# Decoder layer pair on eight cores: half of x3 ahead to the first scores, down product and quantisation by halves, turned scores in three banks

## The chip, the cores and the metric

The kernel runs on the 8 cores of one Trainium2 chip. Each batch row of 512 tokens is shared by two cores, which repeat the recurrent layer and the quantised feed-forward for all 512 tokens and take half of the tokens each (256) from the second attention layer on. The metric is the device time in microseconds of the slowest core. Nothing is exchanged between cores.

## The reference

Six residual steps, each followed by a layer norm over 128 channels:

- x1: a selective state-space layer (scan over tokens);
- x2: a strided convolution over old tokens, written into a memory of 512 places together with the context;
- x3: a feed-forward with 8-bit rounding, `down(silu(gate(x)) * up(x))`, where each product first rounds its input per token (`round(x * 127 / max|x|)`) and weights are -1, 0 or 1 times a scale; inner width 512;
- x4: causal attention over 512 tokens, 16 heads of 8 channels;
- x5: attention to 32 context tokens, 16 heads;
- x6: a shared expert plus the top 2 of 8 experts, inner width 512.

```python
gate = silu(bitlinear(x, w_gate)); up = bitlinear(x, w_up)
x3 = layernorm(x + bitlinear(gate * up, w_down))
weight = softmax(where(causal, q @ k.T * scale, -inf)); x4 = layernorm(x3 + (weight @ v) @ W_proj.T)
```

## The kernel before

Each engine has one instruction stream written out by hand, and the streams meet at semaphores. Tokens lie on 128 partitions, four tiles of 128 tokens (`halves` are tiles 0, 1 and 2, 3). Weights and constants arrive by DMA in the first 37 us and stay on the chip; two stores of the result end the program.

**The quantised feed-forward.** VectorE takes statistics of the residual sums, subtracts the mean (`centred`, L879), takes the row maximum (`cenmax`, L882), first for both halves; then for each half it multiplies by GpSimd's power (`rstd`), takes the reciprocal and writes the scaled, rounded tile `xqf` (L896). TensorE turns the two tiles of a half (L1290), ScalarE copies them (`turned_input`), TensorE makes gate and up products (`gate_up`, L1284 and L1285), ScalarE applies Silu (`gated`), VectorE multiplies gate by up into `hid` (L904), takes the maxima (L908) and scales by their reciprocals (L913) one half after the other. ScalarE finishes the rounding of tiles 0 to 2 (`turned_hidden`), VectorE that of tile 3 (L916). TensorE turns each tile (L1305), ScalarE copies it, and when all four are turned the down products follow, four for each tile (L1320). Between the turns of tiles 1 and 2 TensorE makes two products of 512 columns for the cross attention, folded key weights (L1315), which ScalarE copies after the hidden tiles. VectorE adds the residual (L922), takes statistics of both halves, then applies the norm to both (L763), giving x3. TensorE turns a half of x3 (`turn_half`, L1346), ScalarE copies it, and the products of keys and queries of the tokens of the first half follow (L1328), with the turn of the second half of x3 between the two groups of heads.

`keep_warm(n, bank)` (L1104) issues n products of 512 columns on constants, whose result nobody reads.

**The attention.** Eight steps n: four quads of heads g for the first 128 own tokens (u = 0, 256 keys), then the same for the others (u = 1, 512 keys). A step has four row groups i of 32 partitions, one for each head pair. For every step

- `fill` (L1375) makes the row scores of group i, in a "place", a bank of PSUM; VectorE takes the causal row maximum (`row_maxima`, L943, a pass and a read of the accumulator);
- `maxima` (L1384) turns the four maxima, after some warming products in the same bank (L1382), and VectorE adds them to the queries (`with_maxima`, L953);
- `turned` (L1397) makes the turned scores, keys by tokens, for two groups at a time, each group in a bank of its own (banks 4 to 7); ScalarE takes their exponent (`exponents`, two groups in one activation), GpSimd clears the dead entries of the diagonal blocks (`mask_diagonals`, L473);
- `weigh` (L1428) multiplies by the values.

`beside(n, pair)` issues two fills of a later step and the turned scores of step n for the other pair of row groups. The list `PLACES` (L49 to L67) says in which order the results that pass through a place follow each other: row scores `s`, maxima `m`, second-half keys `K`, queries `Q`, values `V`, and for the first 128 tokens the turns and products up to x5 (`pvT`, `attT`, `x4`, `x4T`, `cs`, `pT`, ...). Place p uses bank p % 3; `take` (L1333) waits until the place three earlier has been drained by VectorE or copied by ScalarE. The order of each engine's stream in this part (L688 on for ScalarE, L1026 on for VectorE, L1538 on for TensorE) is written out to fit this list. `warm_turned` and `warm_place` put warming products between the steps. The experts follow, from `expand(0)` on, about 45 us.

Of the kernel before, what the change touches and what calls it, by code (L numbers as in the profile page):

```python
# [16 lines left out]
P = 128  # L17
# [12 lines left out]
FF = 512  # L30
# [18 lines left out]
def attention_places():  # L49
# [20 lines left out]
PLACES = attention_places()  # L70
BY_ACT = {"K", "Q", "V", "attT", "x4T", "pT", "coT", "x5T"}
# [20 lines left out]
def exps_by(n):  # L92

    return 2 * (n + 1)

# [25 lines left out]
def decoder(nc, a, shapes, out):  # L121
    with ExitStack() as ctx:
# [201 lines left out]
        centred_ready, cenmax_ready = sem("centred_ready"), sem("cenmax_ready")  # L324
# [7 lines left out]
        hq_act, hq_dve = sem("hq_act"), sem("hq_dve")  # L332
# [32 lines left out]
        def place_bank(p):  # L365
            return bank[p % 3]
# [36 lines left out]
        def _(pool):  # L403
# [93 lines left out]
        def _(act):  # L497
# [94 lines left out]

            def turned_hidden(t):
                act.wait_ge(hq_magic, t + 1)
                do(hq[:, t], hid[:, t], ACT.Identity, bias=magic[:, 1:2]).then_inc(hq_act, 1)

# [11 lines left out]
            scaled_residual(0)  # L608
# [3 lines left out]
            gated(1)  # L612
            turned_input(1)
# [3 lines left out]
            gated(3)  # L617
            turned_hidden(0)
            turned_hidden(1)
            for t in range(NT):  # L620
                if t == 1:
                    turned_hidden(2)
                act.wait_ge(hT_ps, t + 1)
                do(hqT[:, t], tiles(bank[6 + t % 2][:].bitcast(BF16)[:, 0:FF]), ACT.Copy).then_inc(hT_sb, 1)
            act.preload_act_table(ACT.Exp)
            act.wait_ge(mq_ps, 2)
            do(mq, bank[4][:], ACT.Copy).then_inc(mq_sb, 1)
# [113 lines left out]
        def _(dve):  # L741
# [184 lines left out]
            for half in range(2):  # L926
                norm_apply(3, half, halves[half], lambda t: res3[:, t], x3)
# [867 lines left out]
```

## Time and profile before

| | us |
|---|---|
| median of 3 runs | 157.06 (156.92 to 157.28) |
| the profiled execution, device time | 158.13 |
| its span, slowest core (core 5) | 156.1 |
| spans of the other cores | 152.3 to 155.4 |
| the same, busy TensorE / VectorE / ScalarE / GpSimd | 136.7 / 83.5 / 70.3 / 44.1 |
| start of the first row scores (L1375) in it | 66.4 |
| start of the experts (L1524) in it | 110.6 |

The span is from the first to the last instruction of one core; the device time of the same execution is 2.0 us longer. Rows of the timeline are instructions in order of time, neighbours of one kind merged: start, busy time, engine, line, operation, what is written and read, shapes, count, and in brackets how long the engine was idle before it and what released it. PE is TensorE's matmul, PEld its weight load, DVE VectorE, ACT ScalarE (all its activations have line L499, a helper), POOL GpSimd. One matmul of f32 operands leaves two records.

### The profile page before, as it was taken

To read this page: it belongs to the slowest core of one execution; us is meant where nothing else is said; L and a number is where in the kernel's file an instruction comes from. 1 tells how busy PE (TensorE), PEld (TensorE's weight loads), DVE (VectorE), ACT (ScalarE), POOL (GpSimd) and SP (SyncE) were. 2 spreads that over 40 slices of the span, in tenths; PEclk is the share of its full clock that TensorE was granted. 3 is DMA by queue.
4 is the path that set the end of the run, shared out by engine and by line. 5 is a ranking of instruction groups with operands and counts; after the bars stand their busy time and mean duration, and the time that the engine had idled before them with its cause. 6 is when DMAs were issued, how large, how long until landed. Compare 5 with 4: busy or idle time off the path is not lost.

```text
span 156.1 us, 3430 instructions; the slowest of 8 cores (152.3 to 156.1 us)
## 1 busy us (share of the span) xinstructions
PE 136.7 (88%) x1329; PEld 100.0 (64%) x1329; DVE 83.5 (54%) x286; ACT 70.3 (45%) x140; POOL 44.1 (28%) x65
## 2 busy tenths in 40 slices
PE   0398989999998688799999898999899998999990
PEld 0134546888743234666755766677698998899980
DVE  0056356879596996365356665932477413363122
ACT  3047674531784849424432433375333921333330
POOL 8504056401730001683333215133060001050001
PEclk9999999999999999999999999999999888899997
DMA  4899999970000000000000000000000000000000
GB/s 120 205 316 306 314 344 319 337 260 7 6 0 0 0 0 0 4 0 4 0 4 0 0 4 0 4 0 4 0 0 6 0 0 0 4 0 17 0 0 17
DMA packets 2657, 10.16 MB, mean 65 GB/s; under 512 B 433, under 2 KB 1105, under 8 KB 2258
## 3 DMA queue, kind: packets, MB, share of 16 engines
q1 hardware_dynamic: 2498, 9.69, 19.9%
q10 hardware_dynamic: 144, 0.26, 0.5%
q8 instruction: 10, 0.16, 0.4%
q14 instruction: 5, 0.04, 0.1%
HBM read 9.82 MB, written 0.13 MB: 64 GB/s over the span
## 4 chain that ended last, share of the span: by engine, by line
PE 55%; DVE 16%; issue 14%; ACT 6%; DMA 4%; POOL 2%; POOLq 0%; DVEq 0%; ACTq 0%
PE bank L1375 7%; PE bank L1524 5%; PE bank L1397 5%; PE bank L1534 5%; PE bank L1328 4%; DMA w_in<-in_w_in 4%; PE bank L1109 3%; PE bank L1138 2%; PE bank L1428 2%; DVE hid_mem L904 2%; DVE stats L752 2%; DVE hmax L908 2%; PE bank L1476 1%; PE bank L1462 1%; PE bank L1186 1%
## 5 line engine op out<-in xcount | busy, mean ns | idle before, releaser
L499 ACT ACTIVATE level_mem<-bank 128x512 f32<-128x512 f32 (+2 forms) x30 | 12.6, 435 | 28.0 <-PE bank L1524 24.0
L423 POOL TENSOR_TENSOR rstd<-var,minus_half 128x2 f32<-128x2 f32 (+1 forms) x12 | 7.5, 627 | 60.2 <-DVE var L757 56.8
L943 DVE CUSTOM_DVE_ANT_0 level_mem<-bank,s_pack_sel 128x256 bf16<-128x256 f32 (+1 forms) x32 | 16.6, 555 | 14.0 <-PE bank L1375 13.9
L499 ACT ACTIVATE decay_mem<-bank 128x384 f32<-128x384 f32 (+2 forms) x20 | 13.7, 683 | 21.6 <-PE bank L1397 19.6
L1534 PE MATMUL bank<-experts,level_mem 128*128 128x128 f32 x144 | 20.1, 286 | 0.8 <-ACT level_mem L499 0.6
L1524 PE MATMUL bank<-x5T,experts 128*128 128x128 f32 x144 | 20.2, 286 | 0.1
L1534 PEld LDWEIGHTS bank<-experts,level_mem 128*128 128x128 f32 x144 | 18.5, 200 | 1.9 <-ACT level_mem L499 1.0
L1524 PEld LDWEIGHTS bank<-x5T,experts 128*128 128x128 f32 x144 | 18.4, 200 | 0.3 <-issue 0.3
L473 POOL TENSOR_TENSOR decay_mem<-decay_mem,s_pack_sel 128x256 int32<-128x256 int32 x16 | 11.6, 726 | 21.5 <-ACT decay_mem L499 21.5
L1375 PE MATMUL bank<-chan_mem 32*128 32x256 f32 (+1 forms) x64 | 16.5, 533 | 0.5 <-DVE smax L943 0.2
L1397 PE MATMUL bank<-conv_mem,chan_mem 32*128 32x128 f32 (+1 forms) x192 | 14.1, 278 | 0.1
L1104 PE MATMUL bank<-warm 128*128 128x512 bf16 x53 | 13.1, 379 | 0.0
L1397 PEld LDWEIGHTS bank<-conv_mem,chan_mem 32*128 32x128 f32 x192 | 12.0, 186 | 1.5 <-DVE conv_mem L953 1.0
L1109 PE MATMUL bank<-xT,w_in 128*128 128x512 f32 x8 | 5.9, 902 | 6.6 <-DMA w_in<-in_w_in 6.6
L1019 DVE SCALAR_TENSOR_TENSOR hq_mem<-bank,gates,hq_mem 128x128 f32<-128x128 f32 x16 | 5.6, 349 | 10.6 <-PE bank L1534 10.5
L777 DVE SCALAR_TENSOR_TENSOR conv_mem<-bank,s_pack_conv,conv_mem 128x511 f32<-128x511 f32 (+2 forms) x6 | 4.4, 747 | 9.7 <-ACT conv_mem L499 9.6
L1375 PEld LDWEIGHTS bank<-chan_mem 32*128 32x128 f32 x64 | 6.3, 182 | 4.4 <-DVE smax L943 3.4
L1109 PEld LDWEIGHTS bank<-xT,w_in 128*128 128x128 f32 x8 | 2.3, 297 | 9.3 <-issue 9.3
L1104 PEld LDWEIGHTS bank<-warm 128*128 128x128 bf16 x53 | 5.0, 99 | 5.0
L438 POOL TENSOR_TENSOR decay_mem<-decay_mem,token_mem 128x512 f32<-128x512 f32 (+1 forms) x4 | 5.6, 1392 | 7.3 <-ACT decay_mem L499 7.3
L1428 PE MATMUL bank<-decay_mem,vpad 128*32 128x128 f32 (+1 forms) x192 | 5.8, 258 | 0.0
L478 POOL TENSOR_TENSOR gexp<-euler,glog 128x8 f32<-128x8 f32 x2 | 3.3, 1648 | 8.4 <-DVE glog L993 8.4
(248 smaller groups left out, 254.2 us busy)
## 6 DMA issues: line engine op xcount, KB each, us to landing
experts<-in_w SPq DMA_DIRECT2D x3, 1536.0 KB, 21.6
s_pack_cross<-in_pack_cross SPq DMA_DIRECT2D x1, 812.0 KB, 14.2
s_pack_ffn<-in_pack_ffn SPq DMA_DIRECT2D x1, 768.0 KB, 11.7
s_pack_lev<-in_pack_lev SPq DMA_DIRECT2D x1, 576.0 KB, 8.8
s_pack_mem<-in_pack_mem SPq DMA_DIRECT2D x1, 560.0 KB, 12.5
s_pack_att<-in_pack_att SPq DMA_DIRECT2D x1, 512.5 KB, 14.6
s_pack_out<-in_pack_out SPq DMA_DIRECT2D x1, 448.0 KB, 9.4
s_pack_bc<-in_pack_bc SPq DMA_DIRECT2D x1, 320.0 KB, 6.8
```

Of the source, the lines that this page charges most:

```text
L423: pool.tensor_tensor(rstd[:, k - 1, tt], var[:, k - 1, tt], minus_half[:, tt], ALU.pow).then_inc(rstd_ready[k - 1], 1)
L473: pool.tensor_tensor(bits, bits, live[:, None, None].broadcast_to([P, 2, 2, OWN]), ALU.mult).then_inc(live_pool, 1)
L499: return nc.scalar.activation(out_, in_, func, **kw)
L943: V.tensor_tensor_reduce(out=masked_scores[:, k % 4, 0:keys], in0=s_[:, 0:keys], in1=tri_q[:, T - keys:], scale=1.0, scalar=NEG, op0=ALU.a ...
L1104: mmul(bank[free][:], warm[:, 0:P], warm[:], start=True, stop=True)
L1109: mmul(bank[c][:], w_in[:, c * P:(c + 1) * P], xT[:], start=True, stop=True).then_inc(xz_ready, 1)
L1328: return mmul(dst, w, moving, start=True, stop=True)
L1375: mmul(take("s", g, u, i)[:, 0:keys], q1[group(i, GROUP), g // 2, g % 2, u * P:(u + 1) * P], kT[group(i, GROUP), g // 2, 0:keys], start=Tr ...
L1397: last = mmul(bank[4 + i][:, t * P:t * P + (u + 1) * P - first], kT[group(i, GROUP), g // 2, t * P:(t + 1) * P], q2[group(i, GROUP), g, fi ...
L1428: last = mmul(bank[3][32 * j:32 * j + 32, base + P - width:base + P], vpad[:, t, 4 * g + j], prob[:, n % 2, j, t * P:t * P + width], start ...
L1524: last = mmul(bank[4 + x % 3][:, c * P:(c + 1) * P], experts[:, e_, c * P:(c + 1) * P], x5T[:, u * P:(u + 1) * P], start=True, stop=True)
L1534: last = mmul(bank[(3, 7)[x % 2]][:, 0:P], act_h[:, x % 3, c], experts[:, e_, FF + c * P:FF + (c + 1) * P], start=c == 0, stop=c == FC - 1)
```

## The change

On VectorE the input quantisation runs by halves: all of tiles 0, 1 up to `xqf`, then tiles 2, 3; GpSimd's order follows (`rstd`, scale, `rstd`, scale), and ScalarE's first residual scaling moves behind `gated(1)`. In the hidden quantisation tile 1 is scaled by ScalarE (`rounded_hidden`), tile 3's last step too. The down products of tiles 0 and 1 stand ahead of the turns of tiles 2 and 3, and the folded products ahead of all turns, in banks 2 and 4; ScalarE's queue is copy 0, copy 1, folded copy 0, rounding 2 and 3, copy 2, copy 3, folded copy 1. The norm of x3's first half is applied before the second half's residual. The second half of x3 is turned in bank 6, behind the first three row scores; the Exp table load follows its copy.

In the attention the places use four banks (0, 1, 2, 7) up to `pT` and three after it; the turned scores of the groups go round three banks (4, 5, 6), with one exponent for each group. The maxima of step n + 1 are turned between the two `beside` of step n, and `with_maxima` stands right behind the second pair of row maxima. `pvT`, `attT` and `x4T` of the first tokens move to other gaps. Warming products: 18 to 13 and 5 to 3 in the quantisation, 4 to eleven among the hidden turns, 9 to 4 ahead of x3's turn; in the attention the counts are in the diff.

```diff
-    behind_maxima = {5: [("attT", 0)], 6: [("x4T", 0)]}
     behind_first_pair = {0: [("K", 0)], 1: [("K", 1)], 2: [("V", 0)], 5: [("x4", 0)], 6: [("cs", 0)]}
-    behind_second_pair = {0: [("Q", 0)], 1: [("Q", 1)], 4: [("pvT", 0)]}
-    places = scores(0, range(GROUPS)) + scores(1, (0, 1))
+    behind_maxima = {5: [("pvT", 0)]}
+    behind_second_pair = {0: [("Q", 0)], 1: [("Q", 1)], 4: [("attT", 0)], 5: [("x4T", 0)]}
+    places = scores(0, range(GROUPS)) + [("m", *steps[0])] + scores(1, (0, 1))
     for n in range(STEPS):
-        places += [("m", *steps[n]), *behind_maxima.get(n, []), *scores(n + 1, (2, 3)), *behind_first_pair.get(n, []),
-                   *scores(n + 2, (0, 1)), *behind_second_pair.get(n, [])]
+        places += scores(n + 1, (2, 3)) + behind_first_pair.get(n, [])
+        if n + 1 < STEPS:
+            places += [("m", *steps[n + 1])] + behind_maxima.get(n + 1, [])
+        places += scores(n + 2, (0, 1)) + behind_second_pair.get(n, [])
...
+TAIL = PLACES.index(("pT", 0))
+PLACE_BANKS = [(0, 1, 2, 7)[p % 4] for p in range(TAIL)] + [(0, 1, 2)[p % 3] for p in range(len(PLACES) - TAIL)]
+def turned_bank(n, i):
+    return 4 + (GROUPS * n + i) % 3
...
@@ GpSimd
             for half in range(2):
-                rstd_of(2, half, slice(2 * half, 2 * half + 2))
-            for half in range(2):
                 pair = slice(2 * half, 2 * half + 2)
+                rstd_of(2, half, pair)
...
-                    pool.wait_ge(exp_done, 2 * n + pair + 1)
+                    pool.wait_ge(exp_done, GROUPS * n + 2 * pair + 2)
@@ ScalarE
+            def rounded_hidden(t):
+                do(hid[:, t], hid[:, t], ACT.Identity, scale=hinv[:, t:t + 1], bias=magic[:, 0:1]).then_inc(hid_scaled, 1)
...
-            scaled_residual(0)
             turned_input(0)
             act.wait_ge(gsc_ready, 1)
             gated(0)
             gated(1)
+            scaled_residual(0)
             turned_input(1)
             scaled_residual(1)
             act.wait_ge(gsc_ready, 2)
             gated(2)
             gated(3)
+            act.wait_ge(hinv_ready, 1)
+            rounded_hidden(1)
             turned_hidden(0)
             turned_hidden(1)
...
+            copy_hidden(0)
+            copy_hidden(1)
+            copy_folded(0)
+            turned_hidden(2)
+            turned_hidden(3)
+            copy_hidden(2)
+            copy_hidden(3)
+            copy_folded(1)
+            copy_x3(0)
+            for a_ in range(2):
+                act.wait_ge(k_ps, a_ + 1)
+                do(kT[:, a_, 0:Q], bank[6 + a_][:, 0:Q], ACT.Identity, bias=k_bias[:, 0:1]).then_inc(k_sb, 1)
+                act.wait_ge(q_ps, a_ + 1)
+                do(q1[:, a_, :, 0:P], tiles(bank[4 + a_][:, 0:Q]), ACT.Copy).then_inc(q_sb, 1)
+            copy_x3(1)
             act.preload_act_table(ACT.Exp)
...
+                for i in (2 * pair, 2 * pair + 1):
+                    do(prob[:, n % 2, i, 0:width], bank[turned_bank(n, i)][:, 0:width], ACT.Exp,
+                       scale=SCORE_SCALE).then_inc(exp_done, 1)
@@ VectorE
-                for t in tt:
+                for t in ((0,), (2, 3))[half]:
                     V.tensor_scalar(hid[:, t], hid[:, t], hinv[:, t:t + 1], MAGIC, ALU.mult, ALU.add).then_inc(hq_magic, 1)
-                if half == 1:
-                    dve.wait_ge(hq_magic, NT)
-                    V.tensor_scalar(hq[:, 3], hid[:, 3], MAGIC, None, ALU.subtract).then_inc(hq_dve, 1)
...
                 norm_stats(3, halves[half], lambda t: res3[:, t])
-            for half in range(2):
                 norm_apply(3, half, halves[half], lambda t: res3[:, t], x3)
...
+            with_maxima(0, 0)
             pair_of_maxima(1, 0)
-            for n in range(5):
-                with_maxima(n % QUADS, n // QUADS)
+            for n in range(4):
                 pair_of_maxima(n + 1, 2)
+                with_maxima((n + 1) % QUADS, (n + 1) // QUADS)
                 pair_of_maxima(n + 2, 0)
@@ TensorE
-            keep_warm(18, 5)
+            keep_warm(13, 5)
...
-                keep_warm(5, 0)
+                keep_warm((5, 3)[half], 0)
...
+            pe.wait_ge(kv_blk, 1)
+            pe.wait_ge(g_act, NT)
+            for i, w in enumerate((c_q, c_bq)):
+                mmul(bank[2 + 2 * i][:], w[:], kblk[:].rearrange("p h k -> p (h k)"), start=True,
+                     stop=True).then_inc(mq_ps, 1)
+            turn_hidden(0)
+            keep_warm(3, 0)
+            turn_hidden(1)
+            keep_warm(2, 0)
+            down(0)
+            down(1)
+            pe.wait_ge(hid_ready, NT)
+            keep_warm(2, 5)
+            turn_hidden(2)
+            turn_hidden(3)
+            keep_warm(4, 5)
+            down(2)
+            down(3)
             arrived(pe, "pack_att")
-            keep_warm(9, 7)
+            keep_warm(4, 7)
...
-                if n >= 1:
-                    pe.wait_ge(exp_done, 2 * n - 1 + pair)
+                if n or pair:
+                    pe.wait_ge(exp_done, GROUPS * n + 2 * pair - 1)
...
             fill(0, 0, 1)
-            pe.wait_ge(x3T_sb, 2)
             fill(0, 0, 2)
+            turn_half(1)
             values_of(bank[3][:, Q:2 * Q], 0).then_inc(v_ps, 1)
+            pe.wait_ge(k_sb, 2)
             fill(0, 0, 3)
+            maxima(0, 2)
             fill(1, 0, 0)
             fill(1, 0, 1)
-            maxima(0, 1)
+            pe.wait_ge(x3T_sb, 2)
             beside(0, 0)
             keys_of(take("K", 0), 0, 1).then_inc(filled, 1)
+            maxima(1, 2)
             beside(0, 1)
...
-            maxima(4, 1)
-            warm_turned(4)
             beside(4, 0)
             weigh(3)
+            maxima(5, 1)
+            warm_place(1, "pvT", 0)
+            turn_weighed(0)
             beside(4, 1)
-            turn_weighed(0)
-            maxima(5, 1)
-            warm_place(2, "attT", 0)
+            warm_place(1, "attT", 0)
             turn_attention(0)
```

## Rows read from the trace of the kernel before

**Rows 1.** Page, shares of the chain that ended last.
```profile
PE 55%; DVE 16%; issue 14%; ACT 6%; DMA 4%; POOL 2%; POOLq 0%; DVEq 0%; ACTq 0%
```

**Rows 2.** Windows, traced core: stretch, length, busy us by engine, clock, DMA share, GB/s.
```profile
53.10:63.20 10.10, 7.55 (x52) 3.65 (x50) 8.43 (x28) 6.90 (x11) 0.94 (x2) 1.00 0.00 0
...
87.60:104.80 17.20, 15.88 (x225) 11.37 (x221) 10.93 (x33) 8.31 (x13) 5.40 (x8) 1.00 0.01 2
```

**Rows 3.** Timeline, 43 to 51: start us, us, engine line op out<-in xcount [idle before <-releaser].
```profile
43.18 4.06 PE L1104 MATMUL bank<-warm 128*128 128x512 bf16 x18
...
44.18 0.42 DVE L882 TENSOR_REDUCE cenmax<-centred 128x2 f32<-128x256 f32 x1
...
46.03 0.42 DVE L882 TENSOR_REDUCE cenmax<-centred 128x2 f32<-128x256 f32 x1
...
47.15 0.48 DVE L896 TENSOR_SCALAR xqf<-centred,ainv 128x128 f32<-128x128 f32 x2
...
48.05 0.48 ACT L499 ACTIVATE xqT<-bank,magic 128x256 bf16<-128x256 f32 x1 [1.58 <-PE bank L1290]
...
48.34 0.48 DVE L896 TENSOR_SCALAR xqf<-centred,ainv 128x128 f32<-128x128 f32 x2
...
50.08 1.41 DVE L904 SCALAR_TENSOR_TENSOR hid_mem<-bank,gsc,gact 128x512 f32<-128x512 f32 x2 [1.26 <-ACT gact L499]
```

**Rows 4.** Timeline, 53 to 67, all engines.
```profile
55.73 1.94 PE L1315 MATMUL bank<-kblk,s_pack_cross 128*128 128x512 f32 x4
...
56.94 0.88 DVE L913 TENSOR_SCALAR hid_mem<-hid_mem,hinv 128x512 f32<-128x512 f32 x2
57.46 0.72 ACT L499 ACTIVATE hq_mem<-hid_mem,magic 128x512 bf16<-128x512 f32 x1 [2.01 <-DVE hid_mem L913]
57.85 0.43 DVE L916 TENSOR_SCALAR hq_mem<-hid_mem 128x512 bf16<-128x512 f32 x1
58.09 1.74 ACT L499 ACTIVATE hq_mem<-bank 128x512 bf16<-128x512 bf16 x3
...
59.03 1.25 PE L1320 MATMUL bank<-wdq,hq_mem 128*128 128x128 bf16 x16
59.74 0.61 DVE L922 SCALAR_TENSOR_TENSOR xqf<-bank,dsc,x 128x128 f32<-128x128 f32 x2 [1.31 <-issue]
...
61.43 0.69 POOL L423 TENSOR_TENSOR rstd<-var,minus_half 128x2 f32<-128x2 f32 x1 [13.24 <-DVE var L757]
...
62.79 0.60 DVE L763 TENSOR_SCALAR x<-xqf,mv,rstd 128x128 f32<-128x128 f32 x2
...
63.27 0.49 PE L1346 MATMUL bank<-s_pack_bc,x 128*128 128x128 f32 x2 [1.05 <-DVE x L763]
...
66.41 0.71 PE L1375 MATMUL bank<-chan_mem 32*128 32x256 f32 x6
```

**Rows 5.** Timeline, 85 to 89, TensorE's rows of step 4.
```profile
85.27 1.30 PE L1375 MATMUL bank<-chan_mem 32*128 32x512 f32 x3
...
87.12 0.54 PE L1428 MATMUL bank<-decay_mem,vpad 128*32 128x64 f32 x16
...
87.59 0.70 PE L1375 MATMUL bank<-chan_mem 32*128 32x512 f32 x2
...
88.65 0.44 PE L1436 MATMUL bank<-s_pack_bc,mix_mem 128*128 128x128 f32 x2
```

**Rows 6.** Timeline, 76 to 78: the maxima's turn, the sum, the turned scores.
```profile
76.90 0.27 PE L1384 MATMUL bank<-s_pack_bc,smax 128*128 128x128 f32 x1
...
77.28 0.29 DVE L953 TENSOR_TENSOR conv_mem<-chan_mem,bank 128x128 f32<-128x128 f32 x1 [0.32 <-PE bank L1384]
...
77.62 0.66 PE L1397 MATMUL bank<-conv_mem,chan_mem 32*128 32x128 f32 x8
```

**Rows 7.** Groups by form, 60 to 107, ScalarE: busy us, mean ns | idle before.
```profile
L499 ACT ACTIVATE decay_mem<-bank 128x896 f32<-128x896 f32 x8 | 7.3, 918 | 9.3 <-PE bank L1397 9.3
L499 ACT ACTIVATE decay_mem<-bank 128x384 f32<-128x384 f32 x8 | 3.9, 491 | 10.2 <-PE bank L1397 10.2
```

More of the change, by code:

```diff
@@ L70, with place_before @@
 PLACES = attention_places()
+TAIL = PLACES.index(("pT", 0))
+PLACE_BANKS = [(0, 1, 2, 7)[p % 4] for p in range(TAIL)] + [(0, 1, 2)[p % 3] for p in range(len(PLACES) - TAIL)]
+def place_before(p):
+    same = [k for k in range(p) if PLACE_BANKS[k] == PLACE_BANKS[p]]
+    return PLACES[same[-1]] if same else None
 BY_ACT = {"K", "Q", "V", "attT", "x4T", "pT", "coT", "x5T"}
@@ L658, in exponents @@
                 width = FIRST if n < QUADS else LATER
-                do(prob[:, n % 2, 2 * pair:2 * pair + 2, 0:width], banks[:, 4 + 2 * pair:6 + 2 * pair, 0:width], ACT.Exp,
-                   scale=SCORE_SCALE).then_inc(exp_done, 1)
+                for i in (2 * pair, 2 * pair + 1):
+                    do(prob[:, n % 2, i, 0:width], bank[turned_bank(n, i)][:, 0:width], ACT.Exp,
+                       scale=SCORE_SCALE).then_inc(exp_done, 1)
             def copy_keys(a_):
@@ L881, in _ @@
                 dve.wait_ge(centred_ready, 2 * half + 2)
-                V.tensor_reduce(cenmax[:, 2 * half:2 * half + 2], centred[:, 2 * half:2 * half + 2], AX.X, ALU.max,
-                                apply_absolute_value=True).then_inc(cenmax_ready, 1)
-            for half in range(2):
-                tt = halves[half]
-                pair = slice(2 * half, 2 * half + 2)
-                dve.wait_ge(cenmax_ready, half + 1)
+                chain(V.tensor_reduce(cenmax[:, pair], centred[:, pair], AX.X, ALU.max, apply_absolute_value=True))
                 dve.wait_ge(rstd_ready[1], half + 1)
@@ L923, in _ @@
                                                   scalar=dsc[:, t:t + 1], in1=x2[:, t], op0=ALU.mult, op1=ALU.add)
-                chain(last)
+                last.then_inc(down_taken, 1)
+                dve.wait_ge(down_taken, half + 1)
                 norm_stats(3, halves[half], lambda t: res3[:, t])
-            for half in range(2):
                 norm_apply(3, half, halves[half], lambda t: res3[:, t], x3)
@@ L1307, in _, with down @@
                 last.then_inc(hT_ps, 1)
-                if t == 0:
-                    keep_warm(4, 0)
-                elif t == 1:
-                    pe.wait_ge(kv_blk, 1)
-                    pe.wait_ge(hid_ready, NT)
-                    for i, w in enumerate((c_q, c_bq)):
-                        mmul(bank[4 + i][:], w[:], kblk[:].rearrange("p h k -> p (h k)"), start=True,
-                             stop=True).then_inc(mq_ps, 1)
-            for t in range(NT):
+            def down(t):
                 pe.wait_ge(hT_sb, t + 1)
@@ L1345, in turn_half @@
                     pe.wait_ge(x_ready[2], 2 * half + k + 1)
-                    last = turn(bank[3 - half][:, k * P:(k + 1) * P], x3[:, 2 * half + k], ident[:])
+                    last = turn(bank[(3, 6)[half]][:, k * P:(k + 1) * P], x3[:, 2 * half + k], ident[:])
                 last.then_inc(x3T_ps, 1)
@@ L1396, in turned @@
                     for i in (2 * pair, 2 * pair + 1):
-                        last = mmul(bank[4 + i][:, t * P:t * P + (u + 1) * P - first],
+                        last = mmul(bank[turned_bank(n, i)][:, t * P:t * P + (u + 1) * P - first],
                                     kT[group(i, GROUP), g // 2, t * P:(t + 1) * P],
@@ L1597, in _ @@
             weigh(5)
+            maxima(7, 1)
             beside(6, 1)
-            maxima(7, 0)
             warm_place(4, "pT", 0)
```

96 lines of the change are left out of this document (47 added, 49 removed).

## The prediction

> **What bounds the kernel now.** I read the page first: the chain that ended last runs 55% of the span through TensorE and 16% through VectorE [rows 1]. Then the stretches of the windows view. In the quantised feed-forward (53.1 to 63.2) TensorE is busy 7.55 of 10.1 us, much of it warming products on constants, and VectorE 8.43; in the late half of the attention (87.6 to 104.8) TensorE is busy 15.9 of 17.2 us and VectorE 10.9 [rows 2]. So there are two regimes: ahead of 63.27 one chain of small steps over VectorE, ScalarE and GpSimd, TensorE mostly waiting or warming; behind 66.41 TensorE's hand-written order. The timeline shows both. The change touches 43 to 105 us of the traced core; what stands before and behind only moves with it. No DMA is added or moved and SP's queue is as before.
>
> **Input quantisation.** VectorE now finishes tiles 0, 1 before it starts tiles 2, 3. From the maximum to the scaled pass is 1.12 us (46.03 to 47.15), so the first half's pass comes at 44.18 + 1.12 = 45.3 in place of 47.15 [rows 3]. TensorE is not there: 18 warming products of 4.06 us become 13, 0.226 us each, so it is free at 43.18 + 2.9 = 46.1. From the first pass at 47.15 to ScalarE's copy at 48.05 is 0.9, half of it the passes and half the turns; so the copy is at 46.1 + 0.45 = 46.55, 1.5 us earlier. VectorE still ends the second half's pass at 48.34 + 0.48 = 48.8, the work in front of it being the same. So the first product gate times up, which waited until 50.08, starts at 48.8: **1.25 us** earlier. ScalarE's residual scaling now sits between two gates and the second input copy, 0.7 us in front of that copy; it is hidden as long as that copy comes about 1.3 us before its old place, since the next half of VectorE is then not waiting. GpSimd computes scale products between its two powers; each has more than 1 us of room.
>
> **Hidden quantisation.** VectorE loses one scaling pass of the first pair (half of such a pair's 0.88 us) to ScalarE, so the second pair's pass, at 56.94, comes 1.25 + 0.44 = 1.7 us earlier, at 55.25 [rows 4]. ScalarE takes that pass (at most 0.7 us, as its 128x512 row at 57.46) in time in which tile 0's input is ready; it delays tile 1 only. The two folded products go ahead of the first turn: 1.94 us of TensorE by the row at 55.73, in what was a wait, so the first turn starts near 54.05 and its copy near 54.5. Down products of tiles 0 and 1 then end at 56.25. In ScalarE's queue the two copies (0.58 each by the row at 58.09) and one folded copy now stand ahead of tile 2's rounding: it goes at 56.45, not 57.46, a gain of 1.0 only of the 1.7; tile 3's goes at 57.1 on ScalarE, not at 57.85 on VectorE. Turns, copies and the last two down products follow as before, four warming products covering the copies, and TensorE ends them at 59.4, against 60.1 (59.03 plus 1.25, less the drain).
>
> **x3's first half.** VectorE's residual of tiles 0, 1 moves from 59.74 to 56.5 [rows 4]. To GpSimd's power is 1.69 us (61.43), that takes 0.69, and the applying pass is next: 2.4 us in all with the pickup, so x3's first two tiles stand at 58.9 to 59.5 instead of from 62.79. The second residual queues behind that pass and behind the down products, so from 59.7, and its x3 at 62.1 to 62.7. TensorE, with four warming products after 59.4, starts the turn at 60.3, not 63.27: 3.0 us. From the turn to the first row scores was 3.14 us (66.41), with the second half's turn in between; that leaves the path, about 0.35. First scores at 63.05: **3.35 us earlier**. The second half is turned behind three score products, at 63.7; x3 is then 1.0 us old, and if that cover went, TensorE would wait in front of all later scores. The Exp table load moves behind the second copy; the first exponent has over 1 us of room.
>
> **Attention.** Two things change sides.
> Gain: a pair of row-score products and a pair of turned-score products use different row groups and overlap when both are ready. Step 4's second pair does: 87.59 to 88.65, 1.06 us. Its first pair does not, because the scores wait for a bank (of three) and the turned ones for VectorE's sum: 85.27 to 87.12, 1.85 us [rows 5]. Five of the eight first pairs (steps 1, 2, 3, 4, 6) are stretched like this, together by 3.0 us. With four banks, and the sum taken right behind the second pair of maxima, all five should overlap.
> Loss: four warming products more on balance, 0.9 us. And VectorE's sum now stands in line, with nothing between: from the turn of the maxima to the sum to the turned scores is 76.90, 77.28, 77.62, 0.72 us [rows 6]. Half of that is covered by the next scores; I charge 0.36 in each of the four steps of double width, 1.45. Three banks for the turned scores make a step wait for the third exponent of the step before; and each exponent is split in two. The rows at 896 and 384 columns give 0.83 ns a column and a fixed 0.17 us, so 16 more cost ScalarE 2.7 us, of which the wait exposes two in a row of late steps, 0.3 [rows 7].
> Sum: 3.0 - 0.9 - 1.45 - 0.3 = **0.35 us** gained. Bounds: 3.0 gained if no charge falls on the path; 5.2 lost if the whole 0.72 stands in line in eight steps (5.8), the warming too (0.9), and only half of the 3.0 comes back. I stand between them, nearer the gain, because step 4's second pair already runs in the new manner, in 1.06.
>
> The Trainium skill speaks against splitting (ScalarE: Activation LUTs, Rules for kernel authors): about 0.3 us for each ACTIVATE beside 0.83 ns an element. The slope agrees with the trace, the fixed part is 0.17 here; by the page the 16 would be 4.8 us of ScalarE, and all of it on the path would leave 1.1 us of slowdown, an estimate.
>
> **Sum.** -3.35 - 0.35 = -3.7 us. The profiled execution took 158.13 us (span 156.1, 2.0 around it), so 154.4 for it; the median of the runs shown is 157.06, 1.07 lower, so 153.4. I take **153.4 us**.
>
> **Rivals.**
> A, the attention's hop (slower). The sum between the maxima's turn and the next scores becomes the loop that sets each step, and the banks don't help. It decides from 3.35 / 8 = 0.42 us a step; the full 0.72 in eight steps is 5.8, so 157.06 - 3.35 + 5.8 = 159.5; with the worse bound above (5.2 in all) 158.9. For it: VectorE has work left in every step and its order loses the pair that hid the hop. Against: TensorE, not VectorE, is full there [rows 2]. Price taken 158.9, chance 0.07.
> B, ScalarE's split on the path: three banks and 32 single exponents add 2.7 us in line: 157.06 - 3.7 + 2.7 = 156.1. ScalarE is free for half of the stretch, against it. Chance 0.13, of which 0.05 ends within the noise (157.06 +- 0.3).
> C, the front gives only what the second half gives: ScalarE's queue (rounding, copies, folded copy) or the warmers hold x3's first half until its second half is near, which comes 1.6 us earlier. 157.06 - 1.6 - 0.35 = 155.1. Chance 0.12.
> D, the clock. TensorE was granted full clock (2.4 GHz) in both stretches [rows 2]. The change takes five warming products away at 43, two at 52 and five ahead of the x3 turn (between the hidden turns there are more, eleven for four). If the grant fell to the 1.2 GHz level for the ten microseconds, up to 7.55 us of products double, 3.85 slower in sum: 160.9. Its holes grow to 0.9 us at most by my times, and 53.1 to 63.2 has 2.5 us of holes already, at full clock. Chance 0.02. The Trainium skill has a rule that would bring it (TensorE: Matmul & The Clock Gate, Part 4): a transpose does not count as TensorE being busy in the way a product does. No row here shows a fall beside turns.
>
> **How the numbers follow.** The forecast, with 151.5 to 154.6 as its own reach, has 0.66; A 0.07, B 0.13, C 0.12, D 0.02. A measurement of this kernel can tell about 0.2%, 0.3 us, from no change. Faster: 0.66 + 0.12 + 0.08 = 0.86; within: 0.05; slower: 0.07 + 0.02 = 0.09. The range takes three quarters of the better attention bound (157.06 - 3.35 - 2.2 = 151.5) and reaches up to B's price: 151.5 to 156.0.
>
> **What would show it.** Right: the first input pass near 45.3 and the gate product near 48.8; the second pair's scaling near 55.3; the first residual near 56.5 and x3's turn near 60.3; the first scores near 63.0, with the maxima as many microseconds earlier; first pairs of 1.1 us in steps 3 and 4; the experts' first product 3.7 us earlier. Wrong: a gap ahead of the second x3 turn (C), more than 0.4 us of wait at every maxima turn (A), turned scores released by ScalarE's exponents (B), a granted clock below 1 between 45 and 66 (D). Were the first scores 3.3 us earlier and the experts' product not, the attention took it back. Times are of the traced core; its start shifts with the input's landing by some tenths.

## The result and the profile after

The changed kernel takes **152.82 us** (median of 4 runs, 152.31 to 153.34) against 157.16 us before (156.92 to 157.28): ratio 0.9726, 95% interval 0.969 to 0.9762, so 4.3 us faster. 153.4 was forecast. Medians, ranges and ratios here are of executions in the faster of two states that these programs show, so one execution each of experiments 7 and 9 and one of the kernel before in each set are left out.

The page's chain that ended last runs more through TensorE and less through VectorE than in [rows 1]:

```profile
PE 61%; issue 14%; ACT 9%; DVE 6%; DMA 4%; POOL 4%; POOLq 0%; DVEq 0%; ACTq 0%
```

The traced core is another one (core 0, span 150.6 us), and its clock of events stands 0.25 us later than the core of before (the warming products start at 43.43, not 43.18). The input quantisation answers to [rows 3]:

```profile
43.43 2.98 PE L1141 MATMUL bank<-warm 128*128 128x512 bf16 x13
...
44.43 0.42 DVE L924 TENSOR_REDUCE cenmax<-centred 128x2 f32<-128x256 f32 x1
...
45.68 0.48 DVE L932 TENSOR_SCALAR xqf<-centred,ainv 128x128 f32<-128x128 f32 x2
...
46.67 0.47 ACT L517 ACTIVATE xqT<-bank,magic 128x256 bf16<-128x256 f32 x1 [0.66 <-PE bank L1327]
...
48.84 0.48 DVE L932 TENSOR_SCALAR xqf<-centred,ainv 128x128 f32<-128x128 f32 x2
...
49.24 1.41 DVE L940 SCALAR_TENSOR_TENSOR hid_mem<-bank,gsc,gact 128x512 f32<-128x512 f32 x2
```

The first half's scaled pass is at 45.68, 1.25 us behind its maximum, where 1.12 was taken; ScalarE's copy comes at 46.67 and gate times up at 49.24. With the offset of 0.25 these are 46.4 and 49.0 (46.55 and 48.8 forecast). The rows that answer to [rows 4]:

```profile
52.27 0.81 ACT L517 ACTIVATE hid_mem<-hid_mem,magic,hinv 128x512 f32<-128x512 f32 x1
...
52.38 1.95 PE L1353 MATMUL bank<-kblk,s_pack_cross 128*128 128x512 f32 x4 [0.35 <-ACT gact L517]
...
55.70 0.88 DVE L950 TENSOR_SCALAR hid_mem<-hid_mem,hinv 128x512 f32<-128x512 f32 x2
...
56.44 1.33 ACT L517 ACTIVATE hq_mem<-hid_mem,magic 128x512 bf16<-128x512 f32 x2
...
56.75 0.61 DVE L956 SCALAR_TENSOR_TENSOR xqf<-bank,dsc,x 128x128 f32<-128x128 f32 x2
...
58.45 0.70 POOL L442 TENSOR_TENSOR rstd<-var,minus_half 128x2 f32<-128x2 f32 x1 [9.76 <-DVE var L797]
...
58.92 0.61 PE L1347 MATMUL bank<-wdq,hq_mem 128*128 128x128 bf16 x8
59.18 0.60 DVE L803 TENSOR_SCALAR x<-xqf,mv,rstd 128x128 f32<-128x128 f32 x2 [0.81 <-POOL rstd L442]
...
60.23 0.38 PE L1390 MATMUL bank<-s_pack_bc,x 128*128 128x128 f32 x2
...
62.12 0.60 DVE L803 TENSOR_SCALAR x<-xqf,mv,rstd 128x128 f32<-128x128 f32 x2 [0.81 <-POOL rstd L442]
...
63.03 0.71 PE L1418 MATMUL bank<-chan_mem 32*128 32x256 f32 x6
...
63.67 0.44 PE L1390 MATMUL bank<-s_pack_bc,x 128*128 128x128 f32 x2
```

ScalarE's work on tile 1 and the folded products run side by side at 52.3, in time that was a wait for TensorE (0.81 us ahead of the first hidden turn before). ScalarE's row at 52.27 is the scaling of tile 1 that VectorE gave up. The second pair's scaling is at 55.70, tile 2's rounding at 56.44, the first residual at 56.75, GpSimd's power at 58.45, x3's first half from 59.18. TensorE turns it at 60.23 and makes the first row scores at 63.03; the second half of x3 is there from 62.12 and is turned at 63.67. Each of these is within 0.35 us of its forecast once 0.25 is taken off; the turn of the first half is the farthest, 0.3 us early.

The stretch that answers to the first of [rows 2], moved by the offset, shows the holes filled: TensorE 9.53 busy of 10.1, at full clock.

```profile
53.30:63.40 10.10, 9.53 (x72) 5.94 (x71) 7.46 (x27) 7.39 (x15) 1.99 (x3) 1.00 0.01 2
```

Two stretches can be read on every core and do not depend on when its input landed, so I use them for all kernels from here on. Front: from the last product of x2 that reads x1 (L1267 before, L1304 now) to the first row scores. Attention: from there to the experts' first product. Each is the difference of the first starts of two lines: 42.45, 66.41 and 110.62 on the traced core of before, 42.70, 63.03 and 106.66 on that of the changed kernel. Over the eight cores of a profile they agree to 0.03 us except where said; the table has the medians of the eight.

| kernel | front | attention |
|---|---|---|
| before | 23.96 | 44.23 |
| changed | 20.34 | 43.63 |

So the front's stretch gave 3.6 us (3.35 forecast) and the attention's 0.6 (0.35 forecast), together 4.2 us of the result's 4.3. From the experts' first product to the end both kernels take 43.9 us. Only cores 4 and 5 of the profile before took 45.4, with a granted clock of 0.81 from 122 to 134; core 5 is the traced one, which is why the two spans, 156.1 and 150.6, differ by more than the gain.

In the attention two places show what did and what did not happen. Starts on TensorE of the changed kernel, answering to [rows 5]:

```profile
69.75 0.48 PE L1418 MATMUL bank<-chan_mem 32*128 32x256 f32 x2
...
70.41 0.70 PE L1373 MATMUL bank<-x3T,s_pack_att 128*128 128x256 f32 x2
...
75.84 0.70 PE L1418 MATMUL bank<-chan_mem 32*128 32x512 f32 x2
...
76.35 1.13 PE L1418 MATMUL bank<-chan_mem 32*128 32x512 f32 x6
...
77.67 0.66 PE L1440 MATMUL bank<-conv_mem,chan_mem 32*128 32x128 f32 x8 [0.19 <-ACT decay_mem L517]
...
78.69 0.54 PE L1471 MATMUL bank<-decay_mem,vpad 128*32 128x128 f32 x16 [0.37 <-POOL decay_mem L491]
```

Step 1's first pair (69.75) is followed by the key product at 70.41, 0.66 us later: overlapped. Step 3's is not. The row scores issued beside steps 2 and 3 run on from 75.84 and 76.35, and the turned scores of step 3 start only at 77.67. What they wait for is the third exponent of step 2, one of three banks, which starts at 77.19:

```profile
77.19 0.55 ACT L517 ACTIVATE decay_mem<-bank 128x192 f32<-128x192 f32 x2 [1.79 <-PE bank L1440]
```

The waits view, 60 to 106, gives the sums (engine and line waited, for whom: us, times, longest). Of the five waits put down to "issue" at L1440, the two ahead of 77.67 and 81.67, steps 3 and 4, are this one, 1.0 us each; the other three, 1.1 us together, come behind 95:

```profile
PEld bank L1440 <- issue: 3.1, 5, 1.0
...
PEld bank L1427 <- DVE smax L977: 1.5, 4, 0.5
```

The weight loads of the row scores by the two pages, before and changed:

```profile
L1375 PEld LDWEIGHTS bank<-chan_mem 32*128 32x128 f32 x64 | 6.3, 182 | 4.4 <-DVE smax L943 3.4
...
L1418 PEld LDWEIGHTS bank<-chan_mem 32*128 32x128 f32 x64 | 5.2, 183 | 2.6 <-issue 1.3
```

Before, they waited 3.4 us for VectorE's maxima; now no wait is put down to the maxima, but the turned scores wait 3.1 and the turn of the maxima 1.5. The exponents by form, answering to [rows 7]:

```profile
L517 ACT ACTIVATE decay_mem<-bank 128x448 f32<-128x448 f32 x16 | 7.8, 541 | 10.0 <-PE bank L1440 10.0
L517 ACT ACTIVATE decay_mem<-bank 128x192 f32<-128x192 f32 x16 | 4.4, 328 | 8.7 <-PE bank L1440 8.7
```

The slope is (541 - 328) / 256 = 0.83 ns a column and the fixed part 0.17 us, as worked out ahead; 12.2 us for 32 in place of 11.2 for 16, one more and not 2.7, since neighbours on ScalarE overlap in the record: two of 328 ns take 0.55 us at 77.19.

### The profile page after: what moved, and what is told of

It is laid out like the page before. It is cut to its first block, busy times and chain, and to the rows that moved or that the text cites. A ratio compares the mean times of both kernels' runs of the same rounds, so it can differ in the third digit from the quotient of the medians.

```text
span 150.6 us, 3436 instructions; the slowest of 8 cores (148.6 to 150.6 us)
## 1 busy us (share of the span) xinstructions
PE 131.3 (87%) x1318; PEld 96.5 (64%) x1328; DVE 83.2 (55%) x284; ACT 72.3 (48%) x158; POOL 44.2 (29%) x65
## 4 chain that ended last, share of the span: by engine, by line
PE 61%; issue 14%; ACT 9%; DVE 6%; DMA 4%; POOL 4%; POOLq 0%; DVEq 0%; ACTq 0%
PE bank L1440 7%; PE bank L1418 5%; PE bank L1146 4%; PE bank L1562 4%; PE bank L1141 4%; PE bank L1572 4%; DMA w_in<-in_w_in 4%; PE bank L1373 3%; ACT decay_mem L517 2%; PE bank L1175 2%; PE bank L1471 2%; POOL rstd L442 2%; PE bank L1425 1%; PE bank L1353 1%; PE bank L1519 1%
## 5 line engine op out<-in xcount | busy, mean ns | idle before, releaser
L517 ACT ACTIVATE decay_mem<-bank 128x192 f32<-128x192 f32 (+2 forms) x36 | 14.6, 452 | 20.8 <-PE bank L1440 18.8
L1572 PE MATMUL bank<-experts,level_mem 128*128 128x128 f32 x144 | 19.2, 277 | 1.0 <-ACT level_mem L517 0.8
L1562 PE MATMUL bank<-x5T,experts 128*128 128x128 f32 x144 | 19.2, 277 | 0.1
L1572 PEld LDWEIGHTS bank<-experts,level_mem 128*128 128x128 f32 x144 | 17.6, 192 | 1.9 <-ACT level_mem L517 1.0
L1562 PEld LDWEIGHTS bank<-x5T,experts 128*128 128x128 f32 x144 | 17.5, 192 | 0.3 <-issue 0.3
L1440 PE MATMUL bank<-conv_mem,chan_mem 32*128 32x128 f32 (+1 forms) x192 | 14.1, 277 | 0.6 <-ACT decay_mem L517 0.6
L1440 PEld LDWEIGHTS bank<-conv_mem,chan_mem 32*128 32x128 f32 x192 | 12.1, 186 | 3.1 <-issue 3.1
L1418 PE MATMUL bank<-chan_mem 32*128 32x256 f32 (+1 forms) x64 | 13.6, 531 | 0.0
L1141 PE MATMUL bank<-warm 128*128 128x512 bf16 x44 | 11.3, 379 | 0.2 <-issue 0.2
L1053 DVE SCALAR_TENSOR_TENSOR hq_mem<-bank,gates,hq_mem 128x128 f32<-128x128 f32 x16 | 5.6, 349 | 10.1 <-PE bank L1572 9.9
L1418 PEld LDWEIGHTS bank<-chan_mem 32*128 32x128 f32 x64 | 5.2, 183 | 2.6 <-issue 1.3
L1141 PEld LDWEIGHTS bank<-warm 128*128 128x128 bf16 x46 | 4.1, 98 | 3.6
L1471 PEld LDWEIGHTS bank<-decay_mem,vpad 128*32 128x32 f32 x192 | 4.3, 109 | 2.0 <-ACT decay_mem L517 1.1
```

The costliest lines, as they stand in the source:

```text
L517: return nc.scalar.activation(out_, in_, func, **kw)
L1141: mmul(bank[free][:], warm[:, 0:P], warm[:], start=True, stop=True)
L1418: mmul(take("s", g, u, i)[:, 0:keys], q1[group(i, GROUP), g // 2, g % 2, u * P:(u + 1) * P], kT[group(i, GROUP), g // 2, 0:keys], start=Tr ...
L1440: last = mmul(bank[turned_bank(n, i)][:, t * P:t * P + (u + 1) * P - first], kT[group(i, GROUP), g // 2, t * P:(t + 1) * P], q2[group(i, G ...
L1471: last = mmul(bank[3][32 * j:32 * j + 32, base + P - width:base + P], vpad[:, t, 4 * g + j], prob[:, n % 2, j, t * P:t * P + width], start ...
L1562: last = mmul(bank[4 + x % 3][:, c * P:(c + 1) * P], experts[:, e_, c * P:(c + 1) * P], x5T[:, u * P:(u + 1) * P], start=True, stop=True)
```

## The experiments

All were timed beside the kernel before on the same chip; its medians there were 157.3 us (experiments 1 to 4), 157.5 (6 to 9) and 157.5 (5 and 10 to 12). Medians of four runs carry some tenths of noise; the stretches carry some hundredths.

**1. The front alone.** The changed quantisation and x3, with the attention's order, places, banks and exponents as before (the code of each experiment is a part of its edit, against the changed kernel where nothing else is said):

```diff
-PLACE_BANKS = [(0, 1, 2, 7)[p % 4] for p in range(TAIL)] + [(0, 1, 2)[p % 3] for p in range(len(PLACES) - TAIL)]
...
+            return bank[p % 3]
...
-            maxima(0, 2)
...
+            maxima(0, 1)
             pe.wait_ge(x3T_sb, 2)
             beside(0, 0)
```

> The changed quantisation and the early first half of x3, with the attention's order, places and exponents as before. My theory, the two parts add up: the first row scores come 3.4 to 3.7 us earlier and the attention takes what it took, so 157.1 - 3.5 = 153.6 us. Rival, the early half of x3 pays only with the new order behind it (the second half, 1.6 us earlier, is what the old order waits for): 155.5 us. A second rival, the attention is worth as much as the front: 155.0 us.

Measured: 153.63 us, ratio 0.9798 (0.9754 to 0.9842); front 20.34, attention 43.88. The first theory holds for the front: x3's early half pays in full with the old attention behind it, and both rivals are out. But the attention did not take what it took: it is 0.35 us shorter than before with nothing of its own order or banks changed. The trace shows where: the first pair of step 1 takes 1.11 us (69.74 to 70.85) for 1.47 before (72.88 to 74.35), as VectorE's sum starts 0.38 us behind the start of the maxima's turn (69.54 to 69.92) in place of 0.74 (72.68 to 73.42). What held that sum back before is not known.

**2. The attention alone.** The quantisation as before, the attention as changed:

```diff
+            keep_warm(18, 5)
...
+            for t in range(NT):
                 pe.wait_ge(hT_sb, t + 1)
...
+            turn_half(1)
```

> The quantisation as before, with the attention's new order, four place banks, three turned banks and single exponents. My theory: 0.35 to 0.5 us faster than before, 156.7 us; from the first row scores to the experts 43.7 us in place of 44.2. Rival, the attention carries half of the gain: 155.0 us. Rival, the single exponents and the hop cost more than the overlap gives when nothing in front has changed: 157.6 us.

Measured: 156.77 us, ratio 0.9965 (0.9933 to 0.9996); front 23.95, attention 43.45. So 0.8 us of the attention's stretch, where 0.5 was expected. The two parts do not quite add up. Taken alone they give 4.0 us (3.6 in the front, 0.35 in the attention) and 0.8; together they give 4.2. Behind the new front the attention's own edits are worth 0.25 us.

**3. The old banks under the new order**, and **4. the same with single exponents**:

```diff
+PLACE_BANKS = [p % 3 for p in range(len(PLACES))]
...
 def turned_bank(n, i):
-    return 4 + (GROUPS * n + i) % 3
+    return 4 + i
```

(in 3 the exponent takes two groups again, as before the change).

> The changed kernel with the banks of before: three for the places, four for the turned scores, one exponent for two groups; the new order of the steps stays. If the fourth place bank carries the attention's gain: 1 us slower than the changed kernel, 153.8 us, first pairs of the steps stretched by the wait for a bank. Rival, what four place banks give is lost again to three turned banks (the trace of after shows waits for the exponent of 1.0 and 0.7 us in steps 3 and 4): within 0.3 us of the changed kernel, 152.8 us.

> As the one with the banks of before, but with one exponent for each group. This prices the splitting alone. My theory, ScalarE has room and 0.3 us of the 2.7 us is exposed: at most 0.3 us over the kernel with paired exponents. Rival, the 2.7 us stand in line: over 2 us over it. Third, the first of two exponents frees its bank sooner: equal or 0.2 us faster.

Measured: 155.02 us (ratio 0.9879, 0.9845 to 0.9913) with attention 45.75, and 155.22 us (0.988, 0.9844 to 0.9917) with attention 45.82. With three place banks and four turned ones the new order is 2.1 us worse than with four and three. The waits of kernel 3 put it down to the places: the row scores wait for VectorE again, in few and long waits.

```profile
PEld bank L1417 <- DVE smax L976: 3.6, 5, 1.1
...
PE bank L1417 <- DVE smax L976: 0.9, 3, 0.4
```

A fourth place bank with four turned banks as well was not tried. The splitting of the exponents costs 0.1 us by the stretch. The forecast priced it at 0.3 and rival B at 2.7: ScalarE has the room.

**5. New banks under the old order** (against the kernel before).

```diff
     behind_maxima = {5: [("attT", 0)], 6: [("x4T", 0)]}
...
+PLACE_BANKS = [(0, 1, 2, 7)[p % 4] for p in range(TAIL)] + [(0, 1, 2)[p % 3] for p in range(len(PLACES) - TAIL)]
...
             def warm_turned(n):
-                pe.wait_ge(exp_done, 2 * n - 1)
-                keep_warm(1, 4)
+                pe.wait_ge(exp_done, GROUPS * n - 2)
+                keep_warm(1, turned_bank(n - 1, 1))
```

> The new front and the new banks (four for places, three for turned scores, single exponents) with the attention's order of before. With it the four combinations of order and banks are complete; from the first row scores to the experts: old order and old banks 43.9 us, new order and old banks 45.7, both new 43.6. If the banks carry the gain whatever the order: 42.9 to 43.4 us, up to 0.7 us faster than the changed kernel, 152.2 us. If banks and order need each other (the fourth bank is what the new order costs): 44.2 to 44.8 us, 154 us, as the old order waits for three turned banks and gets no more places than it uses.

Measured: 153.1 us, ratio 0.975 (0.9691 to 0.9809); attention 43.63. Neither expectation: it equals the changed kernel. The four combinations, in us of the attention's stretch (all with the new front):

| | old banks | new banks |
|---|---|---|
| old order | 43.88 | 43.63 |
| new order | 45.75 | 43.63 |

The new order on its own costs 1.9 us, and with four place banks it costs and gains nothing as it was written. The banks alone give 0.25. My term for the overlap, put down to the order and the banks together, was not what paid. One thing differs beside order and banks: the new order was written with four more warming products, 23 for 19, and experiment 11 takes five of them out and saves 0.4 us. With 18 for 19 the new order stands at 43.2 us against 43.63.

**6. Down products last.**

```diff
             keep_warm(2, 0)
-            down(0)
-            down(1)
             pe.wait_ge(hid_ready, NT)
...
             keep_warm(4, 5)
+            down(0)
+            down(1)
             down(2)
```

> The changed kernel with the down products of tiles 0 and 1 behind the turns of tiles 2 and 3, all else kept. My theory, they are what brings x3's first half ahead: the first residual goes from 56.7 to 59.4 and the whole chain of 2.4 us to x3's turn stands behind it, so the turn comes 2.1 us later and the time is 154.9 us. Rival, the turn of x3 waits for TensorE's and ScalarE's queues of tiles 2 and 3 anyway: at most 0.5 us slower, 153.3 us.

Measured: 155.48 us, ratio 0.9851 (0.9786 to 0.9917); front 22.76, that is 2.4 us more. The chain behind the first residual is on the path once it is later: the residual comes 2.9 us later and x3's turn 2.3, so it had 0.55 us of room.

**7. The norm of the first half last.**

```diff
                 norm_stats(3, halves[half], lambda t: res3[:, t])
+            for half in range(2):
                 norm_apply(3, half, halves[half], lambda t: res3[:, t], x3)
```

> The changed kernel with the norm of x3's first half applied behind the second half's residual and statistics, as before the change. My theory: applied at 61.2 in place of 59.2, TensorE turns it 1.5 us later, 154.3 us. Rival, the second half's chain is now freed by 0.5 us and carries the rest: at most 0.5 us slower, 153.3 us.

Measured: 154.53 us, ratio 0.9788 (0.9707 to 0.9868); front 21.8, 1.5 us more, as expected.

**8. The old input quantisation.**

```diff
             for half in range(2):
+                rstd_of(2, half, slice(2 * half, 2 * half + 2))
+            for half in range(2):
                 pair = slice(2 * half, 2 * half + 2)
-                rstd_of(2, half, pair)
...
-            keep_warm(13, 5)
+            keep_warm(18, 5)
```

(with VectorE's second loop and ScalarE's residual scaling as before).

> The changed kernel with the input quantisation of before: both halves' maxima first, 18 warming products, the residual's scaling ahead. My theory: gate times up 1.1 to 1.25 us later and all behind it too, 154.0 us. Rival, ScalarE's queue of the hidden tiles takes it up (it already hid 0.7 us of the 1.7): 0.5 us slower or less, 153.2 us.

Measured: 154.58 us, ratio 0.983 (0.975 to 0.991); front 21.8, 1.5 us more. No queue behind it takes it up.

**9. No warming products in the front.**

```diff
-                if half == 0:
-                    keep_warm(2, 5)
...
-                keep_warm((5, 3)[half], 0)
...
-            keep_warm(3, 0)
...
-            keep_warm(4, 5)
...
-            keep_warm(4, 7)
...
-            keep_warm(3, 7)
```

> The changed kernel without the warming products between the first input turn and the keys of x3 (26 of them; the 13 ahead of the input turns and those of the attention stay). My theory, the clock does not need them: granted clock 1.00 from 46 to 66 us and 0.0 to 0.3 us faster, 152.7 us. Rival, the clock falls to its lower level in that stretch (rival D of the prediction): products of 0.38 us take 0.7, and the time rises by 1 to 4 us, 154 to 157 us.

Measured: 155.97 us (154.44 to 156.03), ratio 0.9864 (0.978 to 0.9948); front 21.8 on four cores, 22.1 on one and 23.0 on three; attention 43.6 to 44.6 (28 products are gone, two more than the expectation counted). My theory falls. Windows of this kernel, core 5 (stretch, length, busy TensorE, its weight loads, VectorE, ScalarE, GpSimd, granted clock, DMA share, GB/s):

```profile
54.00:58.00 4.00, 2.24 (x28) 1.38 (x25) 3.76 (x14) 3.73 (x7) 0.00 (x0) 1.00 0.00 0
58.00:62.00 4.00, 2.76 (x14) 1.95 (x12) 2.28 (x10) 1.46 (x4) 1.39 (x2) 0.68 0.00 0
62.00:66.00 4.00, 4.00 (x19) 2.95 (x18) 0.85 (x5) 1.39 (x4) 3.50 (x3) 0.50 0.01 4
66.00:70.00 4.00, 4.00 (x29) 2.40 (x28) 2.59 (x14) 2.81 (x9) 1.52 (x2) 0.97 0.00 0
```

and of the changed kernel:

```profile
54.00:58.00 4.00, 3.49 (x32) 1.89 (x30) 3.79 (x13) 3.44 (x7) 0.00 (x0) 1.00 0.00 0
58.00:62.00 4.00, 3.95 (x30) 2.60 (x29) 2.36 (x12) 1.90 (x5) 1.31 (x2) 1.00 0.02 4
62.00:66.00 4.00, 4.00 (x29) 2.44 (x27) 2.16 (x10) 3.30 (x8) 3.20 (x4) 1.00 0.00 0
```

Without the warming TensorE is busy 2.24 us of the four from 54, and the granted clock then goes to 0.68 and 0.50 (the 1.2 GHz level) until about 66, at the moment when products begin to bound. The twelve records of the keys and queries take 3.78 us, where the changed kernel's take 2.01:

```profile
59.30 0.64 PE L1382 MATMUL bank<-s_pack_bc,x 128*128 128x128 f32 x2 [0.58 <-DVE x L803]
60.42 3.78 PE L1365 MATMUL bank<-x3T,s_pack_att 128*128 128x256 f32 x12 [0.47 <-ACT x3T L517]
64.13 1.23 PE L1409 MATMUL bank<-chan_mem 32*128 32x256 f32 x6
```

In the changed kernel TensorE is busy 3.49 and 3.95 us of the same fours and the grant stays 1.00. So the warming products are part of the front's 3.6: 1.5 us of it would be gone without them on four cores, up to 2.7 on the others. They are not free either. Counted from the start of the front (42.33 here, 42.70 in the changed kernel), x3's turn is at 16.97 without them, released by VectorE, and at 17.53 with them, so they cost 0.55 us there; from that turn to the first scores the kernel without them takes 4.83 us, the changed one 2.80.

**10. Turned scores first** in the second pair of steps 2 and 3, **11. one warming product** in place of two ahead of the maxima's turn in steps 0 to 4, **12. both**:

```diff
                 ahead = n + 1 + pair
+                if pair == 1 and n in (2, 3):
+                    turned(n, pair)
                 if ahead < STEPS:
...
-            maxima(0, 2)
+            maxima(0, 1)
```

> The changed kernel with the turned scores ahead of the row scores in the second pair of steps 2 and 3. The trace of after shows the first pairs of steps 3 and 4 waiting for the third exponent of the step before, 1.0 us and more. My theory, that wait is what three turned banks cost: the exponents come 0.4 us or more earlier and the stretch to the experts shrinks by 0.4 to 0.8 us, 152.3 us. Rival, the row scores are then later, VectorE's maxima too, and the turn of the maxima waits: within 0.2 us of the changed kernel.

> The changed kernel with one warming product in place of two ahead of the maxima's turn in steps 0 to 4: five fewer, 0.21 us each. If all stood on the path as in my sum: 1.0 us faster, 151.8 us. Rival, they stand beside waits for VectorE in three of the five steps: 0.2 to 0.4 us faster. Granted clock 1.00 either way; if it falls, over 1 us slower.

> The last two edits together. If the two costs are in different steps they add up: 0.8 us faster than the changed kernel, 152.0 us. Rival, each only moves TensorE into the next wait: no faster than the better of the two.

Measured: 152.82 us (ratio 0.9713, 0.9667 to 0.9755), attention 43.36; 152.48 us (0.9706, 0.9664 to 0.9748), attention 43.20; 152.22 us (0.9681, 0.9642 to 0.9721), attention 42.92. The first pulls step 3's turned scores forward:

```profile
75.67 0.38 PE L1440 MATMUL bank<-conv_mem,chan_mem 32*128 32x128 f32 x2
75.70 0.70 PE L1418 MATMUL bank<-chan_mem 32*128 32x512 f32 x2
...
76.17 1.14 PE L1418 MATMUL bank<-chan_mem 32*128 32x512 f32 x6
76.92 0.66 PE L1440 MATMUL bank<-conv_mem,chan_mem 32*128 32x128 f32 x8
...
79.45 0.33 PE L1427 MATMUL bank<-s_pack_bc,smax 128*128 128x128 f32 x1 [0.43 <-DVE smax L977]
```

From the step's turned scores (75.67) to the next one's (76.92) is 1.25 us, against 1.8 (75.85 to 77.67) in the changed kernel. The waits of this kernel:

```profile
PEld bank L1427 <- DVE smax L977: 2.7, 4, 0.9
...
PEld bank L1440 <- issue: 2.2, 6, 0.4
```

The two waits of 1.0 us for the exponent are down to 0.4 each. But the turn of the maxima, at 79.45 and again a step later, now waits 0.9 us for VectorE where it waited 0.3, and only 0.3 us of the gain reaches the experts. The five warming products give 0.4 and not 1.0; the rest of their time must have stood beside waits. The two add up, 0.7 us of the stretch. As run times the three overlap with the changed kernel's and with each other; by the stretch, equal on all cores, the last is the best version.

## Why the prediction was right, and which terms were not

**The front** stood as forecast: 3.6 us measured for 3.35. Input by halves is worth 1.5 us (experiment 8; 1.25 was worked out), the early down products 2.4 (experiment 6), the early norm 1.5 (experiment 7); they overlap, since each is a step of the same chain, and do not sum. The forecast found the step that limits: x3's first half is ready at 59.78, and TensorE, with hardly a pause since 58 (3.95 us busy of four) on down products and warming products, turns it at 60.23. Experiments 6 and 9 give about the same, 0.55 us of room. The cover that it named for the second half of x3, 1.0 us, is there: ready at 62.72, turned at 63.67. Rival C is out by the same rows, as TensorE shows no gap of its size ahead of that turn, and by experiment 1.

**The attention** came out at 0.6 for 0.35, but that the two are near is in part luck: 0.35 of the 0.6 came with the front (experiment 1), and the terms were off on both sides.
- The gain of 3.0 us by overlapped first pairs: steps 1 and 2 overlap as forecast (0.66 us each for 1.47 and 1.11 before), step 6 too (1.06 for 1.34), together 1.5 us. Steps 3 and 4, counted on for 1.4, gained nothing, for the turned scores wait for the exponent of one of three banks: with the second pair of the step before, the first pair took 2.72 and 2.91 us before and takes 2.85 and 2.87. This is the term that was mis-sized. I took the overlapped pair's 1.06 us as the time of its results; but a turned score issued beside row scores of double width is late for ScalarE (the first exponent of step 2's second pair starts 1.35 us after those scores were issued, 0.77 when they are issued ahead of the row scores in experiment 10), which only matters once the bank is needed again.
- The charges for VectorE's hop (1.45) and the warming (0.9) were too high: five warming products measured 0.4. The hop was not measured by itself. With 1.5 us gained on the pairs, 0.1 lost on steps 3 and 4 and 0.6 left of it, all charges together came to about 0.85 us by this count, against 2.65.
- The splitting, 0.3 charged, measured 0.1. The 0.3 us for each ACTIVATE that the prediction took from the Trainium skill (ScalarE: Activation LUTs, Rules for kernel authors) is stated there for an ACTIVATE whose bias is a pointer to one value per partition. The exponents read no such operand. Two rows of the same trace, with a bias (`s_pack_att`) and without, agree with that:

```profile
L517 ACT ACTIVATE chan_mem<-bank,s_pack_att 128x256 f32<-128x256 f32 x4 | 1.9, 474 | 0.9 <-PE bank L1373 0.8
L517 ACT ACTIVATE chan_mem<-bank 128x256 f32<-128x256 f32 x4 | 1.5, 384 | 0.0
```

Less 0.83 ns for each of 256 columns, 0.26 us stay with the bias and 0.17 without. So the 4.8 us were never a price of this kernel.
- Rival A, the hop as the loop of each step, did not come about: the turn of the maxima waits four times, 1.5 us in all, and not at every step. What the new order costs with the old banks, 1.9 us (experiment 3), is another wait, that of the row scores for a place.
- Rival B's sign did show, turned scores released by ScalarE's exponents at 77.67 and 81.67, but not its price: the wait is for a bank, and the 2.7 us of splitting measured 0.1.

**Rival D**, at 0.02, did not come about, but the reason that I gave against it was weak: that the stretch had holes already and kept its clock. Experiment 9 shows how it comes about: once the fillers were gone the grant fell to 0.50 and the front was 1.5 to 2.7 us longer. The rule of the Trainium skill named there (TensorE: Matmul & The Clock Gate, Part 4), that transposes do not count like products, is not tested by it, because the holes grew as well.

What stays open: why the old order with the new banks and the new order with them end at the same 43.63. The waits differ (in the old order the turned scores wait for VectorE's sums, in the new one for the exponents), the new one carries four more warming products, and that both cost the same may be chance. So does what held VectorE's sum of step 1 back before, the 0.35 us that the new front alone gives back to the attention. An order made for three turned banks, with more than the two moves of experiment 10, was not tried.

## What to carry to other kernels

Where one chain runs over three engines, let half of the data pass through every step before the other half starts, and check each step that shares a queue: here taking back the early down product, the early norm or the early input pass alone cost 1.5 us or more of a gain of 3.6. Work out an order and the buffers that it needs together: the same order cost 1.9 us with three place banks and nothing with four. Count the fillers as part of an order when two orders are compared. Filler products for the clock are to be judged by the granted clock of the stretch behind them, not by the holes that they fill.

## What the runs showed of the hardware

The granted clock fell behind a stretch of scattered small work, without a long pause in it. Without the fillers no idle gap of TensorE between 46 and 67 was longer than 1.0 us on any core. On core 5 the grant was still 1.00 from 54 to 58, while TensorE was busy 2.24 us of four, and 0.50 from 62 to 66, when it had products without a pause. When it fell differed over the cores of one execution: on cores 0, 1, 3 and 6 the grant was 0.50 to 0.59 already from 50 to 54, on the others 1.00. So what taking the fillers out cost was paid in later products, and not by the same amount on every core: 21.8 to 23.0 us of front where the changed kernel has 20.34 on all eight.

An activation that reads a bias operand took 90 ns longer than one of the same size without (474 and 384 ns at 256 columns).

The two stretches are equal within 0.03 us over eight cores whose spans differ by 2 us or more, so a comparison of such stretches resolves what run times don't.
